# A transformer-like block on one core: the order of work at the border of two stages, in the scan stage, and around the second FFN's input

## The edit

In the scan stage, the transposes of the first FFN's rounded input (slot 5) and its first gate products (slot 6) stand ahead of the slot's `drive` on TensorE, its first up products behind it. On ScalarE the normalisation and the copy of the transposed input move ahead within their slots. In slot 10 the second pair's gate products stand ahead of the first pair's `down`, behind a wait for the transposed hidden values. The transposes of the normalised q and k, both in slot 12 before, are in slots 12 and 13, their copies in slots 13 and 14. The second result of the first FFN and the statistics behind it move from slot 14 to slot 15.

At the border, `project(new, 0)` moves into slot 14, `project(new, 1)` stands between the last two `sum_states`, the transposes of the mixer's normalised input stand behind the scores of slot 0, and the first features stand ahead of that normalisation on ScalarE. GpSimd computes its mean and deviation behind all sixteen `read_out`.

In the feature stage, the transposes of the second FFN's rounded input move from slot 6, ahead of the B transposes and the dt product, to the head of slot 7, and ScalarE's copy of them to behind the features of slot 7. The first up products move from slot 7 to slot 8, and VectorE's product with them from slot 8 to slot 9.

```diff
--- before.py
+++ after.py
@@ -595,8 +595,6 @@
                     pool.wait_ge(ffn_a.result.sem, ffn_a.result.at(mid, 1))
-                if turn.has_mid and k == 14:
-                    pool.wait_ge(norm_b.var.sem, norm_b.var.at(mid, 1))
@@ -643,14 +641,14 @@
                         rnorm_done.sem, 1)
-                if turn.has_mid and k == 14:
-                    deviation(norm_b, mid)
...
                         read_out(turn, k)
+                if turn.has_mid:
+                    deviation(norm_b, turn.mid)
                 if turn.has_old:
@@ -744,8 +742,6 @@
                     normalise(norm_a, new, xa, xn_a)
-                if turn.has_mid and k == 3:
-                    ffn_normalise(ffn_a, mid, x1)
                 if turn.has_new and k == 2:
@@ -764,9 +760,6 @@
                                    qk[:].rearrange("p t c -> p (t c)"), ACT.Square).then_inc(squared.sem, 1)
-                if turn.has_mid and k == 5:
-                    act.wait_ge(ffn_a.xt_ps.sem, ffn_a.xt_ps.at(mid, 1))
-                    act.activation(ffn_a.xqt[:], bank[:, 0], ACT.Copy).then_inc(ffn_a.xt.sem, 1)
                 if turn.has_mid and k in (6, 11):
@@ -780,16 +773,14 @@
                         rnorm_rough.sem, 1)
-                if turn.has_new and k == 12:
-                    for b in range(SEQS):
-                        act.wait_ge(znt_ps.sem, znt_ps.at(new, b + 1))
-                        act.activation(
-                            znt[:, b], bank[:, 3].rearrange("p (k t) -> p k t", k=2), ACT.Copy
-                        ).then_inc(znt_done.sem, 1)
+                if turn.has_new and k in (13, 14):
+                    b = k - 13
+                    act.wait_ge(znt_ps.sem, znt_ps.at(new, b + 1))
+                    act.activation(
+                        znt[:, b], bank[:, 3].rearrange("p (k t) -> p k t", k=2), ACT.Copy
+                    ).then_inc(znt_done.sem, 1)
                 if turn.has_mid and k in (10, 14):
                     ffn_ht(ffn_a, mid, (k - 10) // 4)
-                if turn.has_mid and k == 15:
-                    normalise(norm_b, mid, x2, xn_b, layer=1)
@@ -813,9 +804,6 @@
                         xdbl_done.sem, 1)
-                if turn.has_old and k == 7:
-                    act.wait_ge(ffn_b.xt_ps.sem, ffn_b.xt_ps.at(old, 1))
-                    act.activation(ffn_b.xqt[:], bank[:, 6], ACT.Copy).then_inc(ffn_b.xt.sem, 1)
                 if turn.has_mid and k == 7:
@@ -894,13 +882,21 @@
                 for k in range(SLOTS):
+                    if turn.has_mid and k == 3:
+                        ffn_normalise(ffn_a, turn.mid, x1)
                     if turn.has_old and 1 < k + 1 < SLOTS:
                         decay_in(turn.old, k + 1)
+                    if turn.has_mid and k == 5:
+                        act.wait_ge(ffn_a.xt_ps.sem, ffn_a.xt_ps.at(turn.mid, 1))
+                        act.activation(ffn_a.xqt[:], bank[:, 0], ACT.Copy).then_inc(ffn_a.xt.sem, 1)
                     if turn.has_old and k + 2 < STATES:
...
                     features_in(turn.new, 0)
+                if turn.has_mid:
+                    normalise(norm_b, turn.mid, x2, xn_b, layer=1)
+                if turn.has_new:
                     features_in(turn.new, 1)
@@ -912,6 +908,9 @@
                         features_in(turn.new, k + 2)
+                    if turn.has_old and k == 7:
+                        act.wait_ge(ffn_b.xt_ps.sem, ffn_b.xt_ps.at(turn.old, 1))
+                        act.activation(ffn_b.xqt[:], bank[:, 6], ACT.Copy).then_inc(ffn_b.xt.sem, 1)
                     if turn.has_new:
@@ -1039,6 +1038,9 @@
                 dve.wait_ge(f.gu_ps.sem, f.gu_ps.at(group, pair + 1))
+                if f is ffn_a:
...
+                    dve.wait_ge(f.down_ps.sem, f.down_ps.at(group, pair))
                 dve.tensor_tensor(f.h[pair][:], f.h[pair][:],
@@ -1190,9 +1192,9 @@
                     ffn_result(ffn_b_aside, late, (k - 5) // 3, x3, x4)
-                if turn.has_mid and k in (11, 14):
-                    ffn_result(ffn_a, mid, (k - 11) // 3, x1, x2)
-                if turn.has_mid and k == 14:
+                if turn.has_mid and k in (11, 15):
+                    ffn_result(ffn_a, mid, (k - 11) // 4, x1, x2)
+                if turn.has_mid and k == 15:
                     dve.wait_ge(ffn_a.result.sem, ffn_a.result.at(mid, 2))
@@ -1249,6 +1251,8 @@
                     return
+                if k == 9:
+                    hidden_up(ffn_b, old, 0)
                 if k == 11:
@@ -1299,7 +1303,6 @@
                     hidden_gate(ffn_b, old, 0)
-                    hidden_up(ffn_b, old, 0)
                 if k == 13:
@@ -1509,16 +1512,6 @@
                                   wqkv[:], start=False, stop=True).then_inc(qkv_ps.sem, 1)
-                if turn.has_new and k == 5:
-                    pe.wait_ge(v_done.sem, v_done.at(new, TILES))
-                if turn.has_mid and k == 5:
-                    pe.wait_ge(ffn_a.xq_done.sem, ffn_a.xq_done.at(mid, 1))
-                    transpose_tiles(bank[:, 0], ffn_a.xq[:].rearrange(
-                        "p (t c) -> p t c", c=C)).then_inc(ffn_a.xt_ps.sem, 1)
-                if turn.has_mid and k == 6:
-                    pe.wait_ge(ffn_a.xt.sem, ffn_a.xt.at(mid, 1))
-                    gates(ffn_a, mid, 0)
-                    ups(ffn_a, mid, 0)
                 if turn.is_last and k == 0:
@@ -1531,25 +1524,20 @@
                     ups(ffn_b_aside, late, 1)
-                if turn.has_mid and k in (10, 14):
-                    down(ffn_a, mid, (k - 10) // 4)
-                if turn.has_mid and k == 10:
-                    gates(ffn_a, mid, 1)
                 if turn.has_mid and k == 9:
                     ups(ffn_a, mid, 1)
-                if turn.has_new and k == 12:
...
+                if turn.has_new and k in (12, 13):
+                    b = k - 12
                     pe.wait_ge(ffn_a.gu_used.sem, ffn_a.gu_used.at(mid, 2))
                     pe.wait_ge(ffn_a.result.sem, ffn_a.result.at(mid, 1))
-                    for b in range(SEQS):
-                        pe.wait_ge(zn_done.sem, zn_done.at(new, b + 1))
-                        pe.wait_ge(znt_done.sem, znt_done.at(new, b))
-                        for part in range(2):
-                            for t in range(CHUNKS):
-                                last = pe.transpose(
-                                    bank[:, 3, (CHUNKS * part + t) * P:(CHUNKS * part + t + 1) * P],
-                                    qk[:, CHUNKS * b + t, part * C:(part + 1) * C], ident[:])
-                        last.then_inc(znt_ps.sem, 1)
+                    pe.wait_ge(zn_done.sem, zn_done.at(new, b + 1))
+                    pe.wait_ge(znt_done.sem, znt_done.at(new, b))
+                    for part in range(2):
+                        for t in range(CHUNKS):
+                            last = pe.transpose(
+                                bank[:, 3, (CHUNKS * part + t) * P:(CHUNKS * part + t + 1) * P],
+                                qk[:, CHUNKS * b + t, part * C:(part + 1) * C], ident[:])
+                    last.then_inc(znt_ps.sem, 1)
@@ -1601,10 +1589,6 @@
                     last.then_inc(xdbl_ps.sem, 1)
-                if turn.has_old and k == 6:
-                    pe.wait_ge(ffn_b.xq_done.sem, ffn_b.xq_done.at(old, 1))
-                    transpose_tiles(bank[:, 6], ffn_b.xq[:].rearrange(
-                        "p (t c) -> p t c", c=C)).then_inc(ffn_b.xt_ps.sem, 1)
                 if turn.has_mid and k == 6:
@@ -1638,6 +1622,7 @@
                     gates(ffn_b, old, 0)
+                if k == 8:
                     ups(ffn_b, old, 0)
@@ -1656,27 +1641,47 @@
                         hidden_t(ffn_a, mid, (k - 10) // 4)
-                    if turn.has_old:
-                        if k + 1 < STATES:
-                            drive(old, k + 1)
-                        if k > 1:
-                            sum_states(old, k - 2)
...
+                    if turn.has_new and k == 5:
+                        pe.wait_ge(v_done.sem, v_done.at(new, TILES))
+                    if turn.has_mid and k == 5:
+                        pe.wait_ge(ffn_a.xq_done.sem, ffn_a.xq_done.at(mid, 1))
+                        transpose_tiles(bank[:, 0], ffn_a.xq[:].rearrange(
+                            "p (t c) -> p t c", c=C)).then_inc(ffn_a.xt_ps.sem, 1)
+                    if turn.has_mid and k == 6:
+                        pe.wait_ge(ffn_a.xt.sem, ffn_a.xt.at(mid, 1))
+                        gates(ffn_a, mid, 0)
+                    if turn.has_old and k + 1 < STATES:
+                        drive(old, k + 1)
+                    if turn.has_mid and k == 6:
+                        ups(ffn_a, mid, 0)
+                    if turn.has_mid and k == 10:
...
+                        pe.wait_ge(ffn_a.ht_done.sem, ffn_a.ht_done.at(mid, 1))
+                        gates(ffn_a, mid, 1)
+                        down(ffn_a, mid, 0)
```

(25 more changed lines are left out.)

## What the kernel has to compute

```python
x = x + attn_a(_layernorm(x))      # qkv, normalised q and k, features, causal linear attention, w_out
x = x + ffn(_layernorm(x))
x = x + attn_b(_layernorm(x))
x = x + ffn(_layernorm(x))

# attn_a, features of q and k (s: quadrature node):
zn = z / max(norm(z), 1e-12); proj = zn @ omega
feat = (proj ** 2 / sqrt(M)) * exp(clip(proj * sqrt(2 s) - s, -20, 20)) / sqrt(M) * sqrt(w)
# attn_b:
xp, z = split(layernorm_affine(x) @ in_proj_w.T)
u = silu(causal_conv4(xp) + conv_b)
dt_low, B, C = split(u @ x_proj_w.T)
dt = softplus(dt_low @ dt_proj_w.T + dt_proj_b)
h_t = exp(dt_t * A) * h_{t-1} + (dt_t * u_t) * B_t        # 16 states for each channel
y = (sum_n h_t[n] * C_t[n] + u * D) * silu(z)
m = gelu(y @ out_proj_w.T); g = m @ glu_w.T + glu_b
out = g[:128] * sigmoid(g[128:]) + x
# ffn: every operand is rounded to FP4 in blocks of 16
out = q(silu(q(x) @ q(w_gate).T) * (q(x) @ q(w_up).T)) @ q(w_down).T
```

## The kernel as it stood

| | |
|---|---|
| time, median of three runs (lowest to highest) | 1560.27 us (1556.76 to 1560.88) |
| profiled execution: time, span of its profile | 1558.65 us, 1556.8 us |
| TensorE matmul, busy | 1277.6 us (82%) |
| VectorE, busy | 1066.5 us (69%) |
| ScalarE, busy | 855.7 us (55%) |
| GpSimd, busy | 407.1 us (26%) |
| granted TensorE clock, mean | 0.906 of full speed |
| drive of the scan, L1423, TensorE | 278.0 us busy, 61.2 us idle just before it, 57.3 of that ended by VectorE's scan (L1116) |
| projection to features, L1363, TensorE | 152.9 us busy, 64.8 us idle just before it, 64.7 of that ended by ScalarE's square (L683) |

### Its profile

How to read it: one execution, slowest core, us unless ns; L and a number is a source line. 1 busy time by engine, 2 the same in 40 slices (tenths; PEclk the granted TensorE clock), 3 DMA queues, 4 the chain that set the end, 5 groups by cost and what they waited for, 6 DMA issues and landing times. The chain is left out here.

```text
span 1556.8 us, 19283 instructions
## 1 busy us (share of the span) xinstructions
PE 1277.6 (82%) x6505; PEld 766.0 (49%) x6505; DVE 1066.5 (69%) x1671; ACT 855.7 (55%) x1781; POOL 407.1 (26%) x348
## 2 busy tenths in 40 slices
PE   3885789888997889887997889888897888875874
PEld 1433355634664446643664356543655446533643
DVE  1745568676886787776886777866886768755644
ACT  2532677366663667556663666556663665536431
POOL 2010005320343005420253005420254004331541
PEclk9975899998998899998998999998998999986995
DMA  2000002000110002100010002100010001101100
GB/s 65 1 7 0 20 10 61 28 1 28 32 58 7 29 1 61 34 1 28 28 55 14 29 1 60 36 0 29 21 48 21 17 12 51 39 0 42 48 28 7
DMA packets 31409, 41.24 MB, mean 26 GB/s; under 512 B 4617, under 2 KB 14674, under 8 KB 31314
## 3 DMA queue, kind: packets, MB, share of 16 engines
q1 hardware_dynamic: 31314, 40.02, 8.1%
HBM read 37.65 MB, written 2.36 MB: 26 GB/s over the span
## 5 line engine op out<-in xcount | busy, mean ns | idle before, releaser
L610 POOL TENSOR_TENSOR read<-state,c_row 128x1024 f32<-128x1024 f32 x128 | 299.9, 2353 | 334.0 <-DVE state L1116 92.8
L1116 DVE TENSOR_TENSOR_SCAN state<-decay,bank 128x512 f32<-128x512 f32 x256 | 297.9, 1204 | 59.1 <-PE bank L1423 33.2
L1423 PE MATMUL bank<-diagonal,dtu_t 128*128 128x128 f32 x2048 | 278.0, 291 | 61.2 <-DVE state L1116 57.3
L1423 PEld LDWEIGHTS bank<-diagonal,dtu_t 128*128 128x128 f32 x2048 | 260.8, 203 | 103.3 <-issue 88.7
L1439 PE MATMUL bank<-read,ident 128*128 128x512 f32 x512 | 257.0, 630 | 0.0
L1363 PE MATMUL bank<-znt,omega 128*128 128x512 f32 x256 | 152.9, 682 | 64.8 <-ACT sqf L683 64.7
L692 ACT ACTIVATE decay<-dt,neg_a 128x510 f32<-128x510 f32 x256 | 169.1, 710 | 39.7 <-DVE state L1116 39.7
L1126 DVE TENSOR_TENSOR s_sb<-bank,causal 128x512 f32<-128x512 f32 x128 | 87.9, 687 | 131.3 <-PE bank L1376 131.3
L703 ACT ACTIVATE diagonal<-ident,b_t 128x128 f32<-128x128 f32 x512 | 162.3, 391 | 12.6 <-PE bank L1423 12.1
L680 ACT ACTIVATE expf<-bank,minus_s,root2s 128x512 f32<-128x512 f32 x128 | 99.1, 774 | 87.5 <-PE bank L1363 87.0
L1439 PEld LDWEIGHTS bank<-read,ident 128*128 128x128 f32 x512 | 97.9, 212 | 75.0 <-issue 75.0
(11 more groups left out here) (234 smaller groups left out, 1777.5 us busy)
## 6 DMA issues: line engine op xcount, KB each, us to landing
c_row<-c_rows SPq DMA_DIRECT2D x128, 256.0 KB, 3.1
xa<-x_dram SPq DMA_DIRECT2D x8, 256.0 KB, 3.7
out_dram<-x SPq DMA_DIRECT2D x8, 256.0 KB, 2.3
omega<-omega_t_dram SPq DMA_DIRECT2D x1, 512.0 KB
c_rows<-xdbl SPq DMA_DIRECT2D x8, 32.0 KB, 1.6
wqkv<-w_qkv_t_dram SPq DMA_DIRECT2D x1, 192.0 KB
state<-w_down_dram SPq DMA_DIRECT2D x1, 176.0 KB, 2.5
state<-w_gate_dram SPq DMA_DIRECT2D x1, 128.0 KB, 2.1
```

The source lines that it names most:

```text
L610: pool.tensor_tensor(read[:, s % STATE_BUFFERS], state[:, s % STATE_BUFFERS], c_row[:, s % C_BUFFERS].unsqueeze(1).broadcast_to([P, DT, TO ...
L1116: dve.tensor_tensor_scan(state[:, s % STATE_BUFFERS, c], decay[:, s % 2, c].rearrange("p b t -> p (b t)"), bank[:, DRIVE_BANK + c], 0.0, A ...
L1423: last = pe.matmul(bank[:, DRIVE_BANK + c, t * P:(t + 1) * P], dtu_t[:, t, c * P:(c + 1) * P], diagonal[:, s % DIAGONALS, t], start=True, ...
```

## Forecast, written ahead of the run

TensorE was taken to set the pace, busy 154.17 us of a 177 us full turn. Gains of about 15 us a turn, taken as 12.5, made 75 us over six turns: 1485 us predicted, range 1460 to 1520.

## Timing with the edit

Faster: a run takes 5.7% less time than it did.

The changed kernel takes 1470.53 us (median of four, 1469.54 to 1472.54) where the kernel before takes 1559.42 us. The ratio is 0.9433, with a 95% interval of 0.9416 to 0.9451: 88 us less.

A forecast was written before the change was run, and what follows sets the result against it.

The forecast's parts named there:

- the scan stage's gain: Scan stage: gates ahead of `down` give back about 4 us with the clock; split transposes and earlier first gates maybe 1 us.
- the first and last turns: Filling and draining turns: they lack the work that fills gaps, so they add little; nothing counted.
- The border: Before the second projection: TensorE's 5.28 us idle and the half-clock stretch behind it are recovered, 6 to 7 us.
- The stated cause: At the border: the 5.28 us wait comes from ScalarE holding the first features behind the mixer's normalisation.
- The feared stop at the normalisation: Slot 0: late normalisation behind GpSimd's reads stops TensorE over 5.28 us, and the clock; about 1575 us, slower at chance 0.03.
- The second FFN's input: Feature stage: dt product fills the 2.67 us wait; 2 us of it and perhaps 2 us of slow clock return.
- The discount: Full turn: about 15 us cut to 12.5, since VectorE, busy 133.15 us, will put smaller waits in their place.

## Review

### Why the prediction was right, and where its sum was off

The kernel before took 1559.42 us, 1485 was forecast (1460 to 1520), and 1470.53 was measured. Two steps of the forecast did not come out: the size of the scan stage's gain, and the first and last turns, for which nothing was counted. The first made the forecast gain too large, the second too small.

**Main cause.** TensorE sets the pace. It stood idle at two places in each full turn because instructions that could run stood behind a wait in the fixed order of one of the engines, and the change put ready work there. Measured each in its own stretch of the turn, this is worth 5.9 us at the border (from the last QKV product to the mixer's first product) and 4.9 us at the second FFN's input (from the x_dbl product to the transposes of dtu); a third part, in the scan stage, is worth 2.0. Made one by one in the kernel before, the three gave ratios of 0.9804, 0.9853 and 0.9869. A full turn went from 177.5 us to between 164.1 and 167.0; in the profiled turn of 165.5 us, 7 of the 12 us are waits (22.8 us idle became 15.8, added up on TensorE's timeline) and 5 are TensorE's busy time (154.17 to 148.99 us) at a higher granted clock.

**The border: 6 to 7 us expected, 5.9 measured.** The place, the mechanism and nearly the size were right: the second projection waited 5.28 us and ran at half the clock, and now three sets of state sums fill that time. The stated cause was too narrow. It named ScalarE, which held the first features behind the mixer's normalisation. With ScalarE's order alone changed, the stretch became 1.5 us shorter, not 5.9, and the kernel took 0.9954 of the time before: TensorE then waited 2.17 us for the normalisation, for whose input ScalarE had stood idle for 1.62 us until GpSimd had computed it, and the last state sums took 5.40 us for 4.15, as they met the two reads behind that on GpSimd. The rest of the gain needed the moves on TensorE and GpSimd. The feared stop at the normalisation, now behind all reads, is there, but is 0.72 us long in the changed kernel.

**The second FFN's input: 4 us expected, 4.9 measured.** The dt product needs nothing of the second FFN's input and took its place. With this part alone the wait went from 2.67 us to 0.57, and the dt products went through at the full clock. The stretch fell from 47.3 to 42.4 us, in all turns alike: 1.8 us of it idle time, the rest busy time at a granted clock of 0.96 for 0.89. The whole turn became only 3.4 us shorter, as a drive of the scan stage, where nothing was changed, took 3.63 us for 2.18.

**The scan stage: about 5 us expected, 2.0 measured. This is a step that failed.** It took the drive's 3.27 us wait to be a wait for late gate products. Those did come earlier: VectorE's wait for the tanh fell from 3.49 us to 0.60, and this drive's wait to 0.37. But VectorE's chain was the limit: between two scans it rounds half of the FFN's hidden values, five operations in a row, and the next drive can't start before the scan. So the waits for the most part moved one drive on. In a turn of the kernel before they are 1.75, 0.72 and 3.27 us, and 0.78 for ScalarE's copy between the q and k transposes: 6.5 together. With the scan stage's part alone they are 0.67, 2.40, 0.37 and 1.97 us, 5.4 together. These 1.1 us and 0.9 us of busy time are the 2.0 us. (With the untouched second FFN's stretch, which was also shorter in most of its turns, its full turns gained 2.8 us each.) After the whole change the waits are the same four, 0.67, 2.41, 0.37 and 1.97 us. With one VectorE operation of 0.89 us left out of the changed kernel for each pair, the 6.3 us from one drive to the next became 5.38, the waits of 2.41 and 1.97 us fell to 1.48 and 1.05, and the kernel took 1443.84 us (0.9241 for 0.9433). The split of the q and k transposes takes work out of the 1.97 us: with them together the waits there were 0.78 and 0.56 us, 0.63 less, with the same 6.3 us between the drives. That this costs time isn't shown (1468.58 us, with an interval that holds the changed kernel's).

**The first and last turns: nothing counted, 17 us measured.** By the starts of the same products in both traces, the six full turns, the last up to its transposes of dtu, gave 72 us of the 89 us of span. Of the other 17, the first turn and the one after it gave 6.2, and the draining turns 11. The step took these turns to lack the work that fills gaps. But they have the same waits: with only the border part made, the second turn became 4.8 us shorter. In the first draining turn, 8.5 us shorter after the change, a wait of 5.35 us for the second FFN's input became one of 3.33 us for another tile of the mixer, and one of 4.99 us for the mixer's normalised input became 2.30.

**The discount.** From 15 us a turn 12.5 was made, as VectorE would put smaller waits in place. It did, and 12 was measured. The forecast for the full turns, 75 us for 72, was close because the discount made up for the step in the scan stage; the 14 us by which the forecast was too high are the 17 us of the first and last turns less these 3. The scan stage was put 3 us a turn too high and 2.5 us were taken off, a figure not worked out from rows: that these two met is in part luck.

**What stays open.** The three parts one by one add up to 74 us, together they give 88. In their own stretches they nearly add up (5.9 and 2.0 against 8.3 together, by the usual turn). The rest is likely the granted clock: the second FFN's part alone made an unchanged drive, behind a wait of 2.41 us, take 3.63 us where it takes 2.18 in the kernel before; and four runs of the border part alone differ by 8 us, at mean clocks of 0.916 and 0.904 to 0.907. No run here held the clock fixed, so this is argued, not shown.

### What to carry to other kernels

Where the pacing engine waits in front of an instruction, look in its own stream for work that is ready and put it there; and follow the wait over all engines, since moving the order on one of them alone gave a quarter of what the moves on four gave. Before a wait is counted as gained, add up the chain of the engine that ends it over several slots: if that engine works without a pause between the two ends, as VectorE did here in the scan stage, an earlier input only moves the wait on. Count the filling and draining turns by their own rows.

### What the runs showed of the hardware that was not expected

**The clock behind equal waits.** In the changed kernel the drive behind a wait of 2.41 us took 2.18 us in one turn and 3.57 in the next, with nothing different in the instructions. Two rows of TensorE's timeline, a turn apart:

```profile
599.64 2.18 PE L1426 MATMUL bank<-diagonal,dtu_t 128*128 128x128 f32 x16 [2.41 <-DVE state L1118]
766.61 3.57 PE L1426 MATMUL bank<-diagonal,dtu_t 128*128 128x128 f32 x16 [2.41 <-DVE state L1118]
```

The slow stretch cost 1.4 us. The turn with the fast drive was still the longer one, 167.0 us for 165.5, as other stretches of it ran slowly; the shortest took 164.1. A wait of 2 to 3 us on TensorE is thus dearer than it looks, but not always. The Trainium skill says in "TensorE: Matmul & The Clock Gate", section "A second HAM failure mode: psum-queue depth-cycling", of another kernel that frequent short idle times between groups of matmuls make the clock swing between its two levels and cost throughput. The traces agree in direction: a mean granted clock of 0.906 before, 0.934 with fewer waits.

**A VectorE instruction held up by GpSimd.** In the kernel before, the clip of the first features took 2.50 us in the border where it takes 0.43 elsewhere. It ended just after GpSimd's last read-out, which ran from 846.73 to 851.37 us. VectorE's and GpSimd's timelines there:

```profile
849.15 2.50 DVE L1099 TENSOR_SCALAR expf<-expf 128x512 f32<-128x512 f32 x1 [3.27 <-ACT expf L680]
...
852.64 0.43 DVE L1099 TENSOR_SCALAR expf<-expf 128x512 f32<-128x512 f32 x1 [0.20 <-ACT expf L680]
...
846.73 4.64 POOL L610 TENSOR_TENSOR read<-state,c_row 128x1024 f32<-128x1024 f32 x2
```

In the changed kernel no clip takes over 0.43 us, and their sum fell from 65.8 to 53.1 us. Other instructions are still held up, in the scan stage: the two products of q and k with their norms (L1186) take 1.29 us where GpSimd is idle, and 3.08 us from 603.15 us on, where a read-out runs from 602.73 to 605.09 us. The clip hardly counts in the result, since these features were ready at 852.44 us and TensorE, behind the state sums, came to them at 856.52. The Trainium skill's page "SBUF — State Buffer", section "SBUF: two separate sides", says that VectorE and GpSimd share one pair of ports, which a GpSimd instruction, or a VectorE instruction in a mode that uses two ports or with two inputs in SBUF, holds for its whole length while the other is fully blocked. The trace agrees: the clip and the products end only behind a read-out, while the scans, with one input in PSUM, take 1.2 us each beside the read-outs as elsewhere.
